# A graph layer on one core: the second product of each tail pair takes 128 rows in place of 94

**Profiler page.** One profiled execution on the slowest core, in us unless ns is written; L12 is line 12 of the kernel. 1 busy time (PEld: TensorE's weight loads), 2 busy tenths in 40 slices (PEclk: granted clock), 3 DMA queues, 4 the chain that ended last, 5 costly groups with the idle time before them and its releaser, 6 DMA issues.

```text
span 164.9 us, 2195 instructions
## 1 busy us (share of the span) xinstructions
PE 159.6 (97%) x729; PEld 133.9 (81%) x729; DVE 130.1 (79%) x259; ACT 93.6 (57%) x169; POOL 31.3 (19%) x57
## 2 busy tenths in 40 slices
PE   6899999999999999999999999999999999999992
PEld 5568888888888888888888999998888888888881
DVE  1497889888888897799987857989999898976302
ACT  3865889888888946996050634446335566353000
POOL 5252554457455560000000000000000000000000
DMA  4999999999996000000001790004000030003303
GB/s 162 381 410 409 401 414 410 410 410 409 401 320 174 1 0 0 0 0 2 4 0 37 236 424 16 0 0 164 0 0 6 0 127 0 0 0 127 133 0 127
DMA packets 8313, 25.22 MB, mean 153 GB/s; under 512 B 899, under 2 KB 2179, under 8 KB 8301
## 3 DMA queue, kind: packets, MB, share of 16 engines
q1 hardware_dynamic: 7869, 24.38, 39.0%
q10 hardware_dynamic: 432, 0.69, 1.2%
HBM read 22.14 MB, written 2.77 MB: 151 GB/s over the span
## 4 chain that ended last, share of the span: by engine, by line
PE 93%; DMA 3%; DVE 1%; SPq 0%; issue 0%; DVEq 0%
PE bank L892 49%; PE bank L937 40%; DMA AT<-in_adj_t_dram 3%; PE bank L946 2%; PE bank L983 1%; PE bank L944 1%; DVE x_res L750 0%; DVE S L565 0%; SPq L261 0%; SPq L251 0%; DVEq L564 0%
## 5 line engine op out<-in xcount | busy, mean ns | idle before, releaser
L892 PE MATMUL bank<-g,ring 128*128 128x512 f32 (+1 forms) x352 | 80.2, 390 | 0.0
L892 PEld LDWEIGHTS bank<-g,ring 128*128 128x128 f32 (+1 forms) x352 | 66.0, 188 | 14.2 <-issue 0.4
L427 ACT CAST ring<-AT 128x512 fp32r<-128x512 f32 (+1 forms) x49 | 27.9, 588 | 29.4 <-PE bank L937 24.8
L937 PE MATMUL bank<-ring,z 128*128 128x330 f32 (+1 forms) x210 | 39.5, 347 | 0.0
L937 PEld LDWEIGHTS bank<-ring,z 128*128 128x128 f32 x210 | 35.3, 189 | 3.6
L684 DVE TENSOR_TENSOR ring<-AT,ring 128x512 fp32r<-128x512 f32 (+1 forms) x45 | 27.7, 644 | 3.2 <-ACT ring L427 3.0
L750 DVE TENSOR_TENSOR x_res<-x_res,bank 128x512 f32<-128x512 f32 (+1 forms) x18 | 11.1, 643 | 9.7 <-PE bank L937 9.6
L334 POOL TENSOR_TENSOR power<-base,neg_half 128x2 f32<-128x2 f32 (+1 forms) x11 | 13.8, 1259 | 9.7 <-DVE base L596 9.7
L937 PE MATMUL bank<-ring,t_even 128*128 128x512 f32 x60 | 14.1, 390 | 0.0
L937 PE MATMUL bank<-ring,t_odd 128*128 128x512 f32 x60 | 14.0, 390 | 0.0
L582 DVE SCALAR_TENSOR_TENSOR S<-S,AT 128x1024 f32<-128x1024 f32 (+1 forms) x11 | 13.4, 1215 | 0.1
(11 more groups left out here) (80 smaller groups left out, 134.4 us busy)
## 6 DMA issues: line engine op xcount, KB each, us to landing
S<-in_adj_dram SPq DMA_DIRECT2D x9, 677.0 KB, 8.3
AT<-in_adj_t_dram SPq DMA_DIRECT2D x9, 677.0 KB, 9.5
x_in<-in_x_dram SPq DMA_DIRECT2D x11, 256.0 KB, 6.6
x_res<-in_x_t_dram SPq DMA_DIRECT2D x1, 2708.0 KB, 9.3
out_t_dram<-x_res SPq DMA_DIRECT2D x8, 256.0 KB, 2.1
out_t_dram<-x_res SPq DMA_DIRECT2D x4, 165.0 KB, 2.0
S<-in_adj_dram SPq DMA_DIRECT2D x1, 512.0 KB, 6.3
AT<-in_adj_t_dram SPq DMA_DIRECT2D x1, 512.0 KB, 7.1
```

The lines of the kernel that those rows point to most:

```text
L427: nc.scalar.copy(piece(q)[:, 0, 0:cols.stop - cols.start], AT[:, k, cols]).then_inc(heads, 1)
L892: return nc.tensor.matmul(dst, stationary, rhs[0:r, parts[1], :], start=first, stop=final)
L937: last = nc.tensor.matmul(dst[:, cols], stationary(parts[0]), moving[:, parts[1], cols], start=first and parts == (0, 0), stop=final and p ...
```

**Timings so far.**

- time, median of 3 runs: 166.62 us (166.59 to 166.63)
- the profiled execution: 166.65 us, span 164.9 us
- TensorE products (PE): 159.6 us busy, 97%, 729 of them
- weight loads (PEld, beside PE): 133.9 us, 81%
- VectorE (DVE): 130.1 us, 79%
- ScalarE (ACT): 93.6 us, 57%
- GpSimd (POOL): 31.3 us, 19%
- chain that ended last: PE 93%, DMA 3%, DVE 1%
- granted TensorE clock: 1.000 of full speed
- GB/s in slices 11 to 14 of 40 (4.12 us each): 409, 320, 174, 1

**Reference program.**

```python
def _L0_gnn_ref(x, Coefficient2, A):
    def adjacent_mat(adj):
        adj = adj + jnp.eye(adj.shape[0], dtype=adj.dtype)
        deg = jnp.sum(adj, axis=1)
        dinv = jnp.where(deg > 0, deg ** (-0.5), 0.0).astype(adj.dtype)
        return dinv[:, None] * adj * dinv[None, :]
    A_c = jax.lax.stop_gradient(A)
    adj = adjacent_mat((A_c + A_c.T) * 0.5)
    y = Coefficient2 @ adj
    y = y @ x
    return y
h = jnp.maximum(_layernorm(x, axis=-1), 0.0)
x = x + _L0_gnn_ref(h, adj, adj)
```

**Patch.** The second product of each tail pair reads all 128 partitions. For that, the two extra blocks are padded by the host to 128 rows with zeros (96 before), VectorE's operations on the tail's rests and on the tail difference write 128 partitions where they wrote 94, and GpSimd clears partitions 64 to 127 of the tail's second z block once, before ScalarE writes the tail's z into it. Rows 94 to 127 of both operands then hold zeros.

```diff
@@ -146,6 +146,7 @@
         warm_ready = sem("warm_ready")
         zeroed = sem("zeroed")
         tail_slot_cleared = sem("tail_slot_cleared")
+        tail_z_cleared = sem("tail_z_cleared")
         eye_ready = sem("eye_ready")
         tail_eyes_ready = sem("tail_eyes_ready")
         masks_set = sem("masks_set")
@@ -373,6 +374,8 @@
                     add_diagonal(b + 1)
                 if b == BY_KIND:
                     clear_tail_slot()
+            pool.wait_ge(g_ready, NB + 1)
+            nc.gpsimd.memset(z[P // 2:P, X, 1, :].bitcast(f32), 0.0).then_inc(tail_z_cleared, 1)
 
         @block.scalar
         def _(act):
@@ -511,6 +514,8 @@
             head_column(C_SECOND + 2)
             for s, i in enumerate(SECOND):
                 act.wait_ge(chunk_used, C_SECOND + s)
+                if i == NB - 1:
+                    act.wait_ge(tail_z_cleared, 1)
                 z_evac(i, bank[s])
                 for k in range(s * PER_SLOT, (s + 1) * PER_SLOT):
                     head_classic(k)
@@ -638,14 +643,14 @@
                                         ring[:, k % SLOTS, 0, 0:LOC].bitcast(f32), ALU.subtract).then_inc(rests, 1)
 
             def mixed_tail(dst, head, source):
-                return nc.vector.scalar_tensor_tensor(out=dst, in0=head, scalar=minus_rests[0:MIX, :], in1=source,
+                return nc.vector.scalar_tensor_tensor(out=dst, in0=head, scalar=minus_rests[:, :], in1=source,
                                                       op0=ALU.mult, op1=ALU.add)
 
             def rest_tail_row():
                 dve.wait_ge(heads, X + 1)
                 dve.wait_ge(masks_ready, 3)
-                mixed_tail(ring[0:MIX, X % SLOTS, 1, 0:LOC], ring[0:MIX, X % SLOTS, 0, 0:LOC].bitcast(f32),
-                           S[0:MIX, Y % AROWS, 0:LOC]).then_inc(rests, 1)
+                mixed_tail(ring[:, X % SLOTS, 1, 0:LOC], ring[:, X % SLOTS, 0, 0:LOC].bitcast(f32),
+                           S[:, Y % AROWS, 0:LOC]).then_inc(rests, 1)
 
             def rest_g(b):
                 dve.wait_ge(g_head, b + 1)
@@ -675,8 +680,8 @@
                 v = ring[:, c % SLOTS, :, 0:NB * P].rearrange("p t (k c) -> p t k c", c=P)
                 nc.vector.tensor_tensor(v[:, 1, 0:FULL, 0:cols], S_hi[:, 0:FULL, c0:c0 + cols],
                                         v[:, 0, 0:FULL, 0:cols].bitcast(f32), ALU.subtract)
-                mixed_tail(v[0:MIX, 1, FULL, 0:cols], v[0:MIX, 0, FULL, 0:cols].bitcast(f32),
-                           S_hi[0:MIX, Y, c0:c0 + cols]).then_inc(rests, 1)
+                mixed_tail(v[:, 1, FULL, 0:cols], v[:, 0, FULL, 0:cols].bitcast(f32),
+                           S_hi[:, Y, c0:c0 + cols]).then_inc(rests, 1)
 
             def rest_piece(q, k, cols):
                 both, w = piece(q), cols.stop - cols.start
@@ -687,7 +692,7 @@
             def rest_tail_piece(q, cols):
                 both, w = piece(q), cols.stop - cols.start
                 dve.wait_ge(heads, C_THIRD + q + 1)
-                mixed_tail(both[0:MIX, 1, 0:w], both[0:MIX, 0, 0:w].bitcast(f32), AT[0:MIX, Y, cols]).then_inc(rests, 1)
+                mixed_tail(both[:, 1, 0:w], both[:, 0, 0:w].bitcast(f32), AT[:, Y, cols]).then_inc(rests, 1)
 
             def rest_classic(k):
                 rest_piece(CLASSIC + k, k, slice(LOC, N))
@@ -743,7 +748,7 @@
                 dve.wait_ge(rests, C_THIRD + TAIL_11 + 1)
                 nc.vector.tensor_tensor(AT[:, X, M1], AT[:, X, M1], AT[:, X, M2],
                                         ALU.subtract).then_inc(tail_difference, 1)
-                nc.vector.tensor_tensor(AT[0:MIX, Y, M1], AT[0:MIX, Y, M1], AT[0:MIX, Y, M2],
+                nc.vector.tensor_tensor(AT[:, Y, M1], AT[:, Y, M1], AT[:, Y, M2],
                                         ALU.subtract).then_inc(tail_difference, 1)
 
             def add_bank(src, j, cols, signal):
@@ -919,7 +924,7 @@
                     for i in half:
                         product(bank[i][:, :], X, i * P, P, g[:, FULL], P, (0, 0), False, False)
                     for i in half:
-                        product(bank[i][:, :], X, i * P, P, g[:, FULL], MIX, (1, 1), False,
+                        product(bank[i][:, :], X, i * P, P, g[:, FULL], P, (1, 1), False,
                                 True).then_inc(bank_done, 1)
 
             def second(c, dst):
@@ -927,7 +932,7 @@
                 for k in range(NB):
                     ways = ((0, 0), (0, 1), (1, 0)) if k < FULL else ((0, 0), (1, 1))
                     for parts in ways:
-                        last = product(dst, c, k * P, P, g[:, k], MIX if parts == (1, 1) else P, parts,
+                        last = product(dst, c, k * P, P, g[:, k], P, parts,
                                        k == 0 and parts == (0, 0), k == FULL and parts == ways[-1])
                 last.then_inc(chunk_used, 1)
 
@@ -943,7 +948,7 @@
                 both = piece(q)
                 nc.tensor.matmul(dst, z[:, X, 0, j * P:(j + 1) * P], both[:, 0, 0:w], start=first, stop=False,
                                  skip_group_check=reopened)
-                return nc.tensor.matmul(dst, z[0:MIX, X, 1, j * P:(j + 1) * P], both[0:MIX, 1, 0:w], start=False,
+                return nc.tensor.matmul(dst, z[:, X, 1, j * P:(j + 1) * P], both[:, 1, 0:w], start=False,
                                         stop=final, skip_group_check=reopened)
 
             def wait_piece(q):
@@ -1047,7 +1052,7 @@
                             full + np.arange(P - tail, tail)])
 
     def blocks(a):
-        return np.ascontiguousarray(np.pad(a[order], ((0, -len(order) % 32), (0, 0))))
+        return np.ascontiguousarray(np.pad(a[order], ((0, -len(order) % P), (0, 0))))
 
     arrays, args = {}, []
     for name, a in (("x", blocks(x)), ("adj", blocks(adj)), ("adj_t", blocks(adj.T)),
```

**Estimate beforehand.** The prediction took TensorE, busy 159.6 of 164.9 us, to bound the kernel. Its terms summed to 0 to -0.1 us, giving 166.55 us, range 166.3 to 166.9 (faster 0.14, same 0.76, slower 0.10).

**Outcome.** New time over old: 0.9947, so faster.

| | before | after |
|---|---|---|
| median, 6 runs each | 166.61 us (166.24 to 166.91) | 165.70 us (165.24 to 166.00) |
| ratio | 1 | 0.9947, 95% interval 0.9934 to 0.9959 |
| the profiled execution | 166.65 us, span 164.9 us | 166.0 us, span 164.2 us |

A forecast was written before the change was run, and what follows sets the result against it.

The forecast's parts named there:

- TensorE's queue bounds the kernel: Whole kernel: TensorE busy 159.6 of 164.9 us, never idle from 10.43 us on; other engines count only if it waits.
- zeros in 34 more rows cost nothing: 23 of 729 TensorE products: 94 rows take no less time than 128 (392 and 396 ns against 390).
- an odd row count (94 in place of 128) gives back at most 0.1 us: 23 TensorE products: if 2 to 6 ns each are the odd count's price, at most about 0.1 us is regained.
- VectorE, DMA and GpSimd change nothing: Off TensorE: VectorE stays at 1.22 us, 1.0 us more loading is hidden, clearing is needed only some 20 us later.
- strongest way to slower: Tail's factor: 1.0 us extra loading passes through, TensorE waits 0.5 us, time 167.1 us; chance of slower 0.10.

**Why the prediction was wrong.**

The prediction expected 166.55 us, no more than 0.1 us faster; 165.70 us was measured. The main cause of the gain is that second tail products of 94 rows disturbed the rhythm of products that were not changed at all. With 128 rows everywhere the starts of TensorE's products from the first stage to the last lie 0.80 us closer together, and half of that, 0.40 us, is in 120 products of 128 rows and 330 columns that follow one 94-row product directly (18.40 to 18.00 us). With that one product alone at 128 rows the kernel took 165.9 us, 0.9973 of before; with that one alone left at 94 rows it took 166.31 us, 0.9984 of before, and the 120 products took 18.40 us again.

- **That TensorE's queue bounds the kernel** was right: it stays unbroken from about 10 us to 161 us, and what was gained in it shows in the time.
- **That zeros in 34 more rows cost nothing** was right. The Trainium skill says the same of a product's own duration ("TensorE: Matmul & The Clock Gate", section "Why this matters for your kernels"): a single product of 32 rows takes the time of one of 128. The traces agree as to durations, whose ends are modelled: 392 to 396 ns for 94 rows against 390 for 128. They go beyond it: the same products cost their successors time.
- **That an odd row count (94 in place of 128) gives back at most 0.1 us** is the step that failed. It took the 2 to 6 ns by which 94-row products last longer and multiplied them by their number, 23, as if the price fell on the product itself. The intervals between starts show another price: a lone 94-row product in a stream of 512 columns costs 27 ns (233, 237, 233, 231 in place of 226.7 each), mostly on the next three, and one ahead of 120 products of 330 columns costs 0.40 us. Apart from that stretch, the 0.80 us is made of 0.24 in the 512-column third stage, 0.086 in the three column chunks of the second stage and 0.07 in the tail step and the 330-column tail. The term, 0.1 us, was too small by a factor of 8.
- **That VectorE, DMA and GpSimd change nothing** was right. With the data of the change but all products at 94 rows the kernel took 166.41 us, 1.0002 of before. The prediction's strongest way to slower was that 0.41 MB more of loading delays the tail's rows of the factor g and lets TensorE wait 0.5 us; in the trace they were made 0.03 us later, and the wait didn't come.

The hint was in the profile before, in its chain (start us, us, what):

```profile
110.27 20.42 PE bank L937 x90
130.69 0.23 PE bank L944
130.92 0.23 PE bank L946
131.15 0.24 PE bank L944
131.39 0.24 PE bank L946
```

The tail products of the third stage start 0.23 to 0.24 us apart, and of other 512-column products 90 take 20.42 us, 0.227 each. That priced the disturbance near 94-row products. Of the part of the third stage with 330 columns the profile before held only the slow rhythm, all durations 315 ns, with nothing beside it to show that 312 was to be had; so that half of the gain could hardly be foreseen from it.

What stays open is why a product with fewer rows does this. The starts narrow it down: in the trace before, the weight load of a lone 94-row product takes 188 ns like those around it, and the product itself starts on time, 226 ns after the one before it; the first that comes late is the next product, of 128 rows, by 6 ns. So it isn't that its own load takes longer. Nor is the price one of each short product: in the tail step of the kernel with the data of the change and all 23 at 94 rows, four 94-row products in a row and the four of 128 behind them together take 40 ns too much, not four times 27. Whether the small row count itself disturbs, or the change of row count between neighbours, was not tried, and no count but 94 and 96 was. Nor was it tried what else could set the 330-column rhythm right.

Short products are not the only thing that disturbs. The changed kernel has none, and at the start of its tail step four intervals are 236, 228, 233 and 230 ns, 20 ns too much; their cause is not shown.

**What to carry to other kernels.**

Where TensorE runs without a gap, price a product by the intervals between recorded starts, over several products behind it, and not by its duration. An operand short of 128 rows may be worth padding with zeros if the padding is free elsewhere, as it was here; 96 rows did not help. Look first at such a product just ahead of a long run of products with fewer columns, and change that one alone: here it brought 0.45 of the 0.9 us.

**What the runs showed of the hardware that was not expected.**

- A run of 120 equal products has two lasting rhythms: 153.3 ns an interval with all weight loads at 190 ns, or 147 and 153 in turn, mean 150.0, with loads of 187 and 191 ns. In six traces it was the slow one in the four kernels with a 94- or 96-row product directly ahead, the fast one in the two with 128 rows there. With 512 columns the disturbance behind a lone 94-row product fades within four products; behind several close together it took up to eleven (236, 240, 235, 234, 235, 225, 230, 236, 229, 232 and 231 ns after the 330-column tail, in the kernel with one product of 23 at 128 rows). With one product of 23 at 94 rows, the 128 products of 330 columns behind it carried the slow rhythm to their end, and the first three of 512 columns started 236, 233 and 231 ns apart, with no other short product in the kernel.
- The first product of the first stage began between 9.74 and 10.48 us in these traces, in five of them in kernels that are the same up to there: the one with the earliest start, in the slow rhythm, had a profiled time of 165.96 us, the changed kernel with the latest start 166.0 us. This drift is almost as large as the gain, so that traces of a change of this size are compared stage by stage.
